# Local attention: the summed probabilities of two half-row rounds weighed with one stationary operand

### What does this kernel compute?

```python
def local_xl_attention(q, kv, Wq, Wkv, Wc, w):      # w = 64, L = 128, C = 2 chunks
    qp = (q @ Wq).reshape(b, L, nh, dh) / math.sqrt(dh)
    kvp = kv @ Wkv
    k = kvp[..., :dh][:, :, None, :]
    v = kvp[..., dh:][:, :, None, :]
    cq = qp.reshape(b, C, w, nh, dh)
    ck_e = _extend(k.reshape(b, C, w, 1, dh))       # previous, own and next chunk
    attn = jnp.einsum('bcxhd,bzyode->bcxhey', cq, ck_e)
    attn = attn.reshape(b, L, nh, 3 * w)
    probs = jax.nn.softmax(attn, axis=-1)
    cp = probs.reshape(b, C, w, nh, 3, w)
    cv_e = _extend(v.reshape(b, C, w, 1, dh))
    ctx = jnp.einsum('bcwhpd,bzdoep->bcwhe', cp, cv_e)   # sums over both chunks z
    return ctx.reshape(b, L, dm) @ Wc
```

### Which lines change?

The two slots of summed values become one: the rows 0 to 63 hold the summed values in the first half of its columns, the rows 64 to 127 in the second half. Its matmuls take all 128 rows of `probs_sum`, so one matmul per head position serves an even and an odd round. They are issued in the odd rounds only, behind the odd round's matmuls with `probsT`, and the wait for the exponentials of the sums (`B.pb`) goes there with them.

```diff
-        v8 = sb("v8", [S, 4, 4, GW])
+        v8 = sb("v8", [S, 4, 3, GW])
...
-                pool.memset(v8[half * STACK:(half + 1) * STACK, :, 2 + half, ones_at:ones_at + 1], 1.0).then_inc(k0.kvzero, 1)
+                pool.memset(v8[half * STACK:(half + 1) * STACK, :, 2, ones_at:ones_at + 1], 1.0).then_inc(k0.kvzero, 1)
...
-                        last = act.activation(v8[rows, four, 2 + half, first:first + HD], B.ln_bank[rows, BOTH + USED:BOTH + USED + HD], ACT.Copy)
+                        last = act.activation(v8[rows, four, 2, first:first + HD], B.ln_bank[rows, BOTH + USED:BOTH + USED + HD], ACT.Copy)
...
                     for p in range(PT):
-                        pe.matmul(out_rows(B, r, p), v8[:, four, r % 2, :], probsT[:, r % 2, p, :],
-                                  start=(r % 2 == 0), stop=False, skip_group_check=True)
-                    wait(pe, B.pb, 2 * n + r // 2 + 1)
-                    for p in range(PT):
-                        last = pe.matmul(out_rows(B, r, p), v8[:, four, 2 + r % 2, :],
-                                         probs_sum[:, r // 2, p, :], start=False, stop=(r % 2 == 1), skip_group_check=True)
+                        last = pe.matmul(out_rows(B, r, p), v8[:, four, r % 2, :], probsT[:, r % 2, p, :],
+                                         start=(r % 2 == 0), stop=False, skip_group_check=True)
+                    if r % 2 == 1:
+                        wait(pe, B.pb, 2 * n + r // 2 + 1)
+                        for p in range(PT):
+                            last = pe.matmul(out_rows(B, r, p), v8[:, four, 2, :], probs_sum[:, r // 2, p, :],
+                                             start=False, stop=True, skip_group_check=True)
                     last.then_inc(B.o, 1)
```

### What did one profiled run look like?

One profiled execution on the slowest core, in us unless ns is written; L12 is line 12 of the kernel. 1 busy time (PEld: TensorE's weight loads), 2 busy tenths in 40 slices (PEclk: granted clock), 3 DMA queues, 4 the chain that ended last, 5 costly groups with the idle time before them and its releaser, 6 DMA issues. The chain is left out here.

```text
span 1331.7 us, 40642 instructions
## 1 busy us (share of the span) xinstructions
PE 1079.5 (81%) x12487; PEld 710.1 (53%) x12503; DVE 985.5 (74%) x3582; ACT 802.5 (60%) x1649; POOL 570.5 (43%) x753
## 2 busy tenths in 40 slices
PE   2688888865888888887697788888887748999998
PEld 0355555542554545444585465665665535666565
DVE  2599999954676766674664498989998658888885
ACT  1499999962777777776233588888886422333321
POOL 4799999922222222221110365665666601121220
PEclk9899999995999999999799899999998878999999
DMA  7000000002000000000220498988887430000000
GB/s 220 18 3 2 0 0 0 2 1 59 8 2 0 0 0 0 0 1 2 62 60 27 133 243 232 240 230 234 233 234 192 111 127 0 16 9 9 8 9 16
DMA packets 170479, 91.28 MB, mean 69 GB/s; under 512 B 8922, under 2 KB 168804, under 8 KB 170132
## 3 DMA queue, kind: packets, MB, share of 16 engines
q1 hardware_dynamic: 169860, 88.05, 24.3%
q0 software_dynamic: 528, 2.10, 0.6%
HBM read 52.11 MB, written 38.01 MB: 68 GB/s over the span
## 5 line engine op out<-in xcount | busy, mean ns | idle before, releaser
L833 POOL TENSOR_TENSOR rr<-ms_eps,minus_half 128x16 f32<-128x16 f32 x64 | 186.2, 2927 | 19.7 <-DVE ms_eps L1047 19.5
L1190 DVE TENSOR_REDUCE rowmax<-psum 128x4 f32<-128x768 f32 x128 | 123.1, 962 | 66.5 <-PE psum L2170 66.5
L560 PE MATMUL psum<-identb,stacks 128*128 128x128 bf16 x1800 | 138.1, 224 | 29.4 <-DVE stacks L1096 12.4
L560 PEld LDWEIGHTS psum<-identb,stacks 128*128 128x128 bf16 x1800 | 111.2, 100 | 60.0 <-issue 20.1
L1394 DVE CUSTOM_DVE_ANT_0 summed<-psum,pos_score 128x128 f32<-128x128 f32 x512 | 117.9, 286 | 24.5 <-PE psum L2370 18.8
L1972 ACT ACTIVATE pos_rows<-psum 128x512 f32<-128x512 f32 x72 | 43.0, 597 | 143.2 <-PE psum L2554 133.7
L2412 PE MATMUL psum<-consts,summed 128*128 128x128 f32 x512 | 84.2, 289 | 45.3 <-DVE summed L1400 43.6
L1858 ACT ACTIVATE probsT<-psum 128x512 f32<-128x512 f32 x128 | 76.5, 598 | 59.1 <-PE psum L655 39.8
L894 POOL TENSOR_TENSOR rest<-staged,stacks 128x128 f32<-128x128 f32 x32 | 13.8, 430 | 216.7 <-ACT stacks L543 216.7
L384 POOL TENSOR_TENSOR rstd<-vareps,minus_half 128x4 f32 (+1 forms) x16 | 16.9, 1055 | 194.2 <-DVE vareps L375 171.0
L1400 DVE TENSOR_TENSOR summed<-summed,topmost 128x512 f32<-128x512 f32 x128 | 96.2, 751 | 3.4
(11 more groups left out here) (322 smaller groups left out, 2924.3 us busy)
## 6 DMA issues: line engine op xcount, KB each, us to landing
skew<-pos_rows SPq DMA_DIRECT2D x128, 258.0 KB, 3.9
pos_score<-skew SPq DMA_DIRECT2D x128, 256.0 KB, 4.1
X<-in_x_dram POOLq DMA_DIRECT2D x1, 2048.0 KB, 12.2
ctxT<-in_ctx_dram SPq DMA_DIRECT2D x1, 2048.0 KB, 10.7
yT<-in_ctx_dram SPq DMA_DIRECT2D x32, 64.0 KB, 1.8
ctxT<-in_ctx_dram SPq DMA_DIRECT2D x32, 64.0 KB, 1.9
out_dram<-X SPq DMA_DIRECT2D x8, 256.0 KB, 2.3
pos_rows<-in_ctx_dram SPq DMA_DIRECT2D x25, 64.0 KB, 1.9
```

The lines of the kernel that those rows point to most:

```text
L560: last = pe.transpose(turned[:, t, :], stacks[:, which, 2 * t:2 * t + 2, :].rearrange("s h k -> s (h k)"), identb[:, :])
L833: pool.tensor_tensor(out=rr[:, par, i * H:(i + 1) * H], in0=ms_eps[:, i * H:(i + 1) * H], in1=minus_half[:, 0:H], op=ALU.pow).then_inc(A.r ...
L1190: dve.tensor_reduce(rowmax[:, par, PT * r:PT * r + PT].rearrange("s (h b) -> s b h", b=2), B.max_space, AX.X, ALU.max, negate=True).then_i ...
```

### What were the times without the change?

| | |
|---|---|
| measured, median of 3 | 1334.16 us |
| span of the profiled execution | 1331.7 us |
| TensorE busy over the span | 1079.5 us, 81% |
| VectorE | 985.5 us, 74% |
| ScalarE | 802.5 us, 60% |
| GpSimd | 570.5 us, 43% |
| local attention, first to last weighing matmul | 329.6 to 629.3 us |
| L2202 matmuls in it | 1024 of 273 ns median |
| L2206 matmuls in it | 1024 of 273 ns median |

### What did the forecast say?

The prediction took a loop of waits between the engines, about 9.4 us per batch, as the bound. Shortened by 0.33 us x 32 = 10.6 us, 1334.2 us becomes 1323.6 us, range 1319.0 to 1328.5.

### What happened to the run time?

Change in run time: -0.95%.

The kernel after took 1321.76 us (median; 1320.23 to 1322.74), the kernel before 1332.97 us in the same comparison (1330.49 to 1334.47). That is 11.2 us less by the medians, where 10.6 us were forecast, and inside the forecast range of 1319.0 to 1328.5 us. The ratio of the two is 0.9905 with a 95% interval of 0.9884 to 0.9925, or 10.0 to 15.5 us less, so the times alone can't confirm the forecast to half a microsecond. On a second chip the same pair gave 0.9920 (0.9898 to 0.9943).

A forecast was written before the change was run, and what follows sets the result against it.

The forecast's parts named there:

- No engine is full: Whole stage: TensorE busy 235.5 of 280 us, ScalarE and VectorE less; removed matmuls count only where something waits.
- The two gains: One batch period: 0.22 us of the first half and 0.33 us of the second; loop shortens by 0.33, not 0.55.
- 0.22 us of the first half: First half of the period: one group of matmuls less, so following TensorE, then ScalarE work comes 0.22 us earlier.
- 0.33 us of the second: Second half of the period: the turning loses the group and its wait ahead of it and starts 0.33 us earlier.
- The placing of the maxima: Second half: the turning needs the largest scores, placed at 506.04; this goes back over VectorE and GpSimd, gaining nothing from first half.
- The turning can start 0.33 us earlier: Turning of the next queries on TensorE: start near 506.12 instead of 506.45, 0.33 us earlier.
- ScalarE is free for the copy at 506.73: ScalarE copy behind the turning (L1743): ScalarE free at 506.95 less 0.22 us, 506.73; copy starts at about 506.78.
- 0.33 us x 32 is 10.6 us: Whole stage of 32 batches: everything from L1743 on follows the 0.33 us, so 10.6 us less.
- The other side: Less busy TensorE granted mean clock 0.92: some 20 us more, ending near 1344 us; slower by over 0.2%: chance 0.02.

The follow-up runs named there:

- the fastest version: Kernel after with the key remainder moved behind the maxima and the sums of rounds 0 and 1 behind turn_attn; 1316.88 us, ratio 0.9836 to the kernel before.

### Why was the prediction right?

The main cause of the 11.2 us: the turning of the next queries no longer stands behind the weighing with the summed probabilities and its wait for ScalarE, and so starts about 0.3 us earlier in every batch, as soon as VectorE has placed the largest scores. The step from batch to batch fell from 9.49 to 9.20 us. With this reordering alone and no matmul removed, 29 batches of the stage took 269.61 us against 276.90 before and 267.95 with the whole change. The removed work has a part of its own, but a smaller one that mostly overlaps with it: with the matmuls removed and the order kept, the 29 batches took 270.74 us.

- *No engine is full, so a removed matmul counts only where something waits for it.* Held. The stage went from 299.5 to 288.7 us with TensorE busy less of the time than before, 81% of a 270 us window against 84% of a 280 us one. With the exponentials of rounds 2 and 3 made 0.13 us earlier still, by weighing the sums of rounds 0 and 1 later, but the same placing of the maxima, the 29 batches took 267.94 us: not a hundredth of a microsecond per batch was gained. The Trainium skill, in "Perfetto Trace Analysis", section "Identifying the Most-Contended Engine", says to optimise the engine with the highest occupancy first, and to judge TensorE not by its matmul busy share but by how much of its peak rate it uses and by the busy share of its weight loads. This stage does not follow the rule: TensorE had the highest busy share (84%), by its weight loads it had 49% (137.80 of 280 us) and ScalarE was highest with 73% (203.22 us), and yet moving one VectorE instruction, with no engine's work made less, gained another 5.0 us.
- *The two gains, 0.22 us of the first half and 0.33 us of the second, don't add.* Held, and it was the step on which the number hung; added up they would have made 17.6 us. The removed matmuls alone, order kept, saved 6.16 us in the 29 batches, 0.21 us a batch; moving the sums and their wait, no matmul removed, 7.29 us, 0.25 us a batch; both together 8.95, 0.31. The reason given held too: with the change the exponentials of rounds 2 and 3 come 4.59 us after those of rounds 0 and 1 instead of 4.81, while the placing of the maxima starts 6.14 us after them instead of 6.16.
- *The placing of the maxima is what the second half ends on once the sums are out of the way.* Held. A small extra VectorE cast that put it off by 0.09 us lengthened the period by 0.085 us in the kernel after and by nothing in the kernel before. Placing the maxima before VectorE's wait for GpSimd shortened the 29 batches by 5.0 us in the kernel after and by 0.15 us in the kernel before.
- *The turning can start 0.33 us earlier.* A little too large: I gave 0.08 us from the end of the placing to the start of the turning, and the trace shows 0.13 us (509.18, 509.31). The step measured 0.29 us in an ordinary period.
- *ScalarE is free for the copy at 506.73, close behind the maxima.* The reason given was off, harmlessly. I took the end of the copy before as the earliest start; with only the order changed, the next copy started 0.92 us after the start of a copy of 1.04 us. The Trainium skill, "ScalarE: Activation LUTs", section "What ACT_TABLE_LOAD costs", says that back-to-back activations overlap by about 93 ns; here they overlap by 0.12 us, so the trace agrees within 0.03 us. In the kernel after the two copies stand 1.12 us apart, so ScalarE was 0.20 us from being the limit, where my numbers left 0.05 us, which is why it did not matter.
- *0.33 us x 32 is 10.6 us.* The mechanism was right, and that the number came within 0.6 us was partly luck, an error in the step made up by the rest: 0.29 x 32 is 9.3 us, and the stage shrank by 10.8 us. The periods that end a turn of the program's loop, one in four, gained 0.35 us (9.93 to 9.58), which adds 0.4 us; some 1 us came off the first and last batches. That 1 us can't be credited to the change: the kernel before, and the kernel before with one small cast added, took the same for the 29 batches to 0.02 us and still differ by 3.2 us in the whole stage. The remaining 0.4 us to the measured 11.2 is within what runs of one kernel differ by.
- *The other side, a lower clock with a less busy TensorE.* It did not come: the granted clock was 1.00 in the middle of the stage before and after, with TensorE busy 235.52 of 280 and 218.16 of 270 us.

### What carries over to other kernels?

In a loop over several engines, sum the chain that ends last and ask at each step which wait comes second: a gain is worth no more than the distance to it. Two edits on parallel branches of such a loop give less than their sum, here 7.29 and 6.16 us alone and 8.95 us together, and an edit that measures as nothing may count once the other branch is shortened: weighing the sums of rounds 0 and 1 later gave 0.0 us alone, and 4.15 us in 29 batches once the maxima were placed earlier. Where removed work and a moved wait come in one change, try each alone; here the moved wait was the larger part. And work that is only moved still costs its time where it lands: sums put behind one matmul brought that matmul 0.21 us forward and the projection behind them almost nothing.

### What did the runs show of the hardware that I had not expected?

- VectorE started a second small cast 0.09 us after the first when it did not wait for its result (510.35, 510.44), and the instruction that did wait 0.23 us after (510.67). The Trainium skill, "VectorE: DVE Perf Modes", says in its "Rules for kernel authors" to minimise the count of operations, not of semaphores, because the pipeline is emptied regardless. For these 128x16 operations the runs don't agree that only the count matters: the step without a wait took 0.09 us and the step with one 0.23 us.
- Every fourth period is longer than the others in every variant: 9.93 against 9.49 us before, 9.58 against 9.20 us after, 9.23 against 8.89 us in the fastest version. The program's loop takes four batches a turn, so it is likely the turn that costs this 0.35 to 0.44 us; no run took the loop away.
- Executions differ at the edges of the stage and hardly in its middle. With the cast added to the kernel before, the profiled span was 1340.7 us, 9 us more than the kernel before in another run, while the 29 batches took 276.92 against 276.90 us. The whole stage took 302.7 against 299.5 us, so 3 of the 9 us lie at its edges and the rest in the other stages. Between 620 and 636 us the granted clock was 0.79, and 0.90 in the kernel before. Counting periods in the trace resolved 0.1 us where the ratios have intervals of some 5 us.
